# Key and query projections in fp32 with the weights standing, in a gated cross-attention block

**Trace summary.** One profiled execution on the slowest core, in us unless ns is written; L12 is line 12 of the kernel. 1 busy time (PEld: TensorE's weight loads), 2 busy tenths in 40 slices (PEclk: granted clock), 3 DMA queues, 4 the chain that ended last, 5 costly groups with the idle time before them and its releaser, 6 DMA issues.

```text
span 150.4 us, 2080 instructions; the slowest of 8 cores (145.6 to 150.4 us)
## 1 busy us (share of the span) xinstructions
PE 135.4 (90%) x692; PEld 106.3 (71%) x692; DVE 118.1 (79%) x130; ACT 106.7 (71%) x188; POOL 62.0 (41%) x46
## 2 busy tenths in 40 slices
PE   5288999899599999979998899999999997999992
PEld 5155556366287678758885688888878875889892
DVE  1159985539999977895999989969998968995472
ACT  3156777769538987689997894999799849994110
POOL 2006335534604251847995061008000992049630
PEclk9999999999959999999999999999999999999999
DMA  5799998799999999979892999999989999600002
GB/s 87 80 388 245 328 236 243 222 307 348 206 298 406 350 322 301 378 200 370 308 362 81 316 285 331 314 331 342 351 281 324 257 382 325 240 0 4 0 0 70
DMA packets 12252, 38.42 MB, mean 255 GB/s; under 512 B 1873, under 2 KB 2129, under 8 KB 9426
## 3 DMA queue, kind: packets, MB, share of 16 engines
q1 hardware_dynamic: 12240, 38.30, 80.4%
q10 hardware_dynamic: 2, 0.00, 0.0%
HBM read 38.03 MB, written 0.26 MB: 255 GB/s over the span
## 4 chain that ended last, share of the span: by engine, by line
issue 31%; DMA 25%; POOL 17%; PE 15%; SPq 6%; ACT 3%; DVE 2%; POOLq 0%; ACTq 0%; DVEq 0%
DMA stage<-weights_dram 25%; POOL w_lo L270 11%; POOL bias_mask L290 6%; SPq L213 5%; ACT w_hi L572 2%; DVE w_lo L737 1%; PE ps_out L370 1%; PE ps_out L378 1%; PE ps_out L372 1%; PE ps_pv L420 1%; PE ps_pv L425 1%; ACT k_t L582 1%; PE ps_s L410 1%; PE ps_v L347 1%; PE ps_v L346 1%
## 5 line engine op out<-in xcount | busy, mean ns | idle before, releaser
L737 DVE TENSOR_TENSOR w_lo<-stage,w_hi 128x2048 fp32r<-128x2048 f32 (+1 forms) x22 | 53.6, 2448 | 7.8 <-ACT w_hi L575 7.7
L575 ACT CAST w_hi<-stage 128x2048 fp32r<-128x2048 f32 x22 | 41.7, 1911 | 5.2 <-DMA stage<-weights_dram 4.8
L270 POOL TENSOR_TENSOR w_lo<-stage,w_hi 128x512 fp32r<-128x512 f32 x17 | 27.2, 1605 | 38.2 <-ACT w_hi L572 30.6
L726 DVE TENSOR_TENSOR w_lo<-stage,w_hi 128x512 fp32r<-128x512 f32 x30 | 28.5, 985 | 10.0 <-ACT w_hi L572 10.0
L290 POOL TENSOR_TENSOR bias_mask<-bias_stage,mask_add 128x512 f32<-128x512 f32 x8 | 18.5, 2311 | 33.0 <-DMA bias_stage<-bias_dram 33.0
L572 ACT CAST w_hi<-stage 128x512 fp32r<-128x512 f32 x40 | 23.6, 621 | 10.8 <-DMA stage<-weights_dram 10.5
L590 ACT ACTIVATE prob<-scores,neg_max 128x128 f32<-128x128 f32 x32 | 12.5, 392 | 4.2 <-DVE neg_max L750 4.2
L346 PE MATMUL ps_k<-w_hi,cx_hi_t 128*128 128x512 f32 x32 | 14.8, 463 | 0.2 <-ACT w_hi L572 0.2
L346 PE MATMUL ps_q<-w_hi,xn_hi_t 128*128 128x512 f32 x32 | 13.9, 435 | 0.7 <-ACT w_hi L572 0.6
L346 PE MATMUL ps_v<-w_hi,cx_hi_t 128*128 128x512 f32 x32 | 13.2, 414 | 0.0
L347 PE MATMUL ps_k<-w_hi,cx_lo_t 128*128 128x512 f32 x32 | 12.9, 402 | 0.0
(11 more groups left out here) (140 smaller groups left out, 243.9 us busy)
## 6 DMA issues: line engine op xcount, KB each, us to landing
stage<-weights_dram SPq DMA_DIRECT2D x22, 1024.0 KB, 11.6
stage<-weights_dram SPq DMA_DIRECT2D x40, 256.0 KB, 12.0
bias_stage<-bias_dram SPq DMA_DIRECT2D x8, 256.0 KB, 11.9
wf<-w_t_dram SPq DMA_DIRECT2D x4, 256.0 KB, 16.1
cx_stage_t<-ctx_t_dram SPq DMA_DIRECT2D x1, 256.0 KB, 3.3
x_tok<-x_dram SPq DMA_DIRECT2D x1, 256.0 KB, 7.5
lora_b_sb<-lora_bt_dram SPq DMA_DIRECT2D x1, 256.0 KB, 11.2
lora_a_t<-lora_a_dram SPq DMA_DIRECT2D x1, 256.0 KB, 11.9
```

What stands on the lines that cost most here:

```text
L270: g_.tensor_tensor(out=w_lo[:, n % RING, c, :], in0=stage[:, n % STAGES, c, :], in1=as_f32(w_hi[:, n % RING, c, :]), op=ALU.subtract).then ...
L575: a.copy(w_hi[:, n % RING, :, :], stage[:, n % STAGES, :, :]).then_inc(block_hi, 1)
L726: v.tensor_tensor(w_lo[:, n % RING, c, :], stage[:, n % STAGES, c, :], as_f32(w_hi[:, n % RING, c, :]), ALU.subtract).then_inc(block_split, 1)
L737: v.tensor_tensor(w_lo[:, n % RING, own, :], stage[:, n % STAGES, own, :], as_f32(w_hi[:, n % RING, own, :]), ALU.subtract).then_inc(block ...
```

**Starting point.**

| | before |
|---|---|
| median of three runs | 153.32 us (152.16 to 153.61) |
| span of the profiled execution, slowest core | 150.4 us |
| spans of the eight cores | 145.6 to 150.4 us |
| TensorE busy | 135.4 us, 90% |
| TensorE weight loads | 106.3 us, 71% |
| VectorE busy | 118.1 us, 79% |
| ScalarE busy | 106.7 us, 71% |
| GpSimd busy | 62.0 us, 41% |
| bytes moved by DMA | 38.42 MB, mean 255 GB/s |

**Reference program.**

```
x, y: 128 tokens x 512 per core;  ctx: 128 x 512;  32 heads of 128
y   = layernorm(x);  xn = rmsnorm(y) * ln_weight
q   = xn  @ w_q.T     k = ctx @ w_k.T     v = ctx @ w_v.T      (512 -> 4096 each)
s   = softmax(q k^T + position_bias, masked), per head, 128 x 128
x2  = x + tanh(g_xattn) * (y + concat(s v) @ w_out.T)          (4096 -> 512)
out = x2 + tanh(g_ffn) * (z @ W.T + bias + low-rank part of z),  z = layernorm(x2)
```

**Modification.** Keys and queries no longer go through the split. Their weight blocks stay in fp32 in the stage slot and are the standing operand of 16 fp32 matmuls of 128 token columns; the result is already in the transposed form, and one copy by ScalarE takes it out of PSUM. The transposes, the token-form copies and the shared turning bank go. Only v and o blocks are split, in halves of two chunks, with all of the second step on VectorE, and the ring of split blocks has two slots in place of four. There are nine stage slots in place of five; a slot of keys or queries comes free when TensorE is done with the block, a slot of values or output weights when it has been split. Four blocks in place of ten are loaded in chunks of 256 KiB. Keys have two PSUM banks and two copies in SBUF. The order of the stream and of all engines is new, the split of the feed-forward weights moves from GpSimd and the end of the kernel to VectorE and the loop, and 14 warming matmuls in place of 6 open the kernel.

```diff
+WARM_UP = 14
+STAGES = 9
+RING = 2
+CHUNKED = 4
...
-STREAM = [block for it in range(G + 2) for block in blocks_used(it)]
...
+STREAM = [("k", 0), ("k", 1), ("q", 0), ("v", 0), ("q", 1), ("v", 1), ("k", 2), ("o", 0), ("q", 2), ("v", 2), ("o", 1)]
+for _g in range(3, G):
+    STREAM += [("k", _g), ("q", _g), ("v", _g), ("o", _g - 1)]
+STREAM += [("o", G - 1)]
 PLACE = {block: n for n, block in enumerate(STREAM)}
-W_AFTER = [PLACE[block] for block in (("o", G - 3), ("v", G - 1), ("o", G - 2), ("o", G - 1))]
-def pool_chunk(n):
-    return NC - 2 if n < CHUNKED else NC - 1
-def his_through(n, chunks=NC):
-    return NC * n + chunks if n < CHUNKED else NC * CHUNKED + n - CHUNKED + 1
-def splits_through(n, chunks=NC):
-    return (NC - 1) * n + chunks - (chunks > pool_chunk(n)) if n < CHUNKED else (NC - 1) * CHUNKED + n - CHUNKED + 1
+SPLIT = [block for block in STREAM if block[0] in "vo"]
+NTH = {block: m for m, block in enumerate(SPLIT)}
...
-        k_tok, q_tok, v_tok = sb("k_tok", [P, GF]), sb("q_tok", [P, GF]), sb("v_tok", [P, GF])
-        k_t, q_t = sb("k_t", [P, HG * S]), sb("q_t", [P, HG * S])
+        v_tok = sb("v_tok", [P, GF])
+        k_t, q_t = sb("k_t", [P, 2, HG * S]), sb("q_t", [P, HG * S])
...
+                    before = STREAM[n - STAGES]
+                    if before[0] in "kq":
+                        sp.wait_ge(block_used, n - STAGES + 1)
+                    else:
+                        sp.wait_ge(half_split, 2 * NTH[before] + 2)
...
+            def turned(kind, g, bank, tokens):
                 n = PLACE[kind, g]
-                if g >= 1:
-                    pe.wait_ge(bank_read, g)
                 for c in range(NC):
-                    if (kind, g, c) == ("v", 0, 2):
-                        pe.wait_ge(xs_done, 1)
-                        turn(xs_tok, ps_x, x_turned)
-                    if n < CHUNKED or c == 0:
-                        pe.wait_ge(block_hi, his_through(n, c + 1))
-                    t.matmul(bank[:, :], l_hi[:, c, :], w_hi[:, n % RING, c, :], start=c == 0, stop=False)
-                    t.matmul(bank[:, :], l_lo[:, c, :], w_hi[:, n % RING, c, :], start=False, stop=False)
-                pool_last = [c for c in range(NC) if c != pool_chunk(n)] + [pool_chunk(n)]
-                for c in pool_last:
-                    if n < SHARED and c == pool_chunk(n):
-                        pe.wait_ge(pool_split, n + 1)
-                    elif n < CHUNKED or c == 0:
-                        pe.wait_ge(block_split, splits_through(n, c + 1))
-                    last = t.matmul(bank[:, :], l_hi[:, c, :], w_lo[:, n % RING, c, :], start=False,
-                                    stop=c == pool_last[-1])
+                    wait_block(pe, n, c)
+                    for j in range(HG):
+                        last = t.matmul(bank[:, head(j)], stage[:, n % STAGES, c, head(j)], tokens[:, c, :],
+                                        start=c == 0 and j == 0, stop=c == NC - 1, skip_group_check=True)
                 last.then_inc(block_used, 1)
...
+            def keys(g):
+                if g >= 2:
+                    pe.wait_ge(kt_ready, g - 1)
+                turned("k", g, ps_k[g % 2], cx_t)
+            def queries(g):
+                if g >= 1:
+                    pe.wait_ge(qt_ready, g)
+                turned("q", g, ps_q, xn_t)
...
+            def values(g):
+                m = NTH["v", g]
+                if g >= 1:
+                    pe.wait_ge(v_copied, g)
+                for c in range(NC):
+                    if c % 2 == 0:
+                        pe.wait_ge(half_hi, 2 * m + c // 2 + 1)
+                    t.matmul(ps_v[:, :], cx_hi[:, c, :], w_hi[:, m % RING, c, :], start=c == 0, stop=False)
+                    t.matmul(ps_v[:, :], cx_lo[:, c, :], w_hi[:, m % RING, c, :], start=False, stop=False)
+                for c in range(NC):
+                    if c % 2 == 0:
+                        pe.wait_ge(half_split, 2 * m + c // 2 + 1)
+                    last = t.matmul(ps_v[:, :], cx_hi[:, c, :], w_lo[:, m % RING, c, :], start=False, stop=c == NC - 1)
+                last.then_inc(block_used, 1)
...
+            pe.wait_ge(cx_in, 16)
+            keys(0)
             pe.wait_ge(ln_w_in, 16)
             t.matmul(ps_ln_w[:, :], ones[:, :], ln_w_row[:, :], start=True, stop=True).then_inc(ln_w_spread, 1)
+            keys(1)
+            pe.wait_ge(xs_done, 1)
+            turn(xs_tok, ps_x, x_turned)
...
-            for it in range(3, G - 1):
-                keys(it)
-                attend(it - 2)
-                turn_queries(it - 1)
-                queries(it)
-                score(it - 1)
-                turn_keys(it)
-                values(it - 1)
-                out_project(it - 2, range(HG)).then_inc(block_used, 1)
-                turn_probs(it - 1)
...
+            for g in range(3, G - 1):
+                keys(g)
+                turn_probs(g - 1)
+                queries(g)
+                attend(g - 1)
+                values(g)
+                score(g)
+                out_project(g - 1, range(HG)).then_inc(block_used, 1)
...
+            def hi(kind, g):
+                m, n = NTH[kind, g], PLACE[kind, g]
+                if m >= RING:
+                    act.wait_ge(block_used, PLACE[SPLIT[m - RING]] + 1)
+                for h in range(2):
+                    wait_block(act, n, 2 * h)
+                    wait_block(act, n, 2 * h + 1)
+                    a.copy(w_hi[:, m % RING, 2 * h:2 * h + 2, :],
+                           stage[:, n % STAGES, 2 * h:2 * h + 2, :]).then_inc(half_hi, 1)
+            def copy_kt(g):
+                act.wait_ge(block_used, PLACE["k", g] + 1)
+                if g >= 2:
+                    act.wait_ge(s_done, g - 1)
+                a.copy(k_t[:, g % 2, :], ps_k[g % 2][:, :]).then_inc(kt_ready, 1)
+            def copy_qt(g):
+                act.wait_ge(block_used, PLACE["q", g] + 1)
+                if g >= 1:
+                    act.wait_ge(s_done, g)
+                a.copy(q_t[:, :], ps_q[:, :]).then_inc(qt_ready, 1)
...
+            for g in range(3, G):
+                exps(g - 1)
+                hi("v", g)
+                copy_kt(g)
+                copy_pt(g - 1)
+                hi("o", g - 1)
+                copy_qt(g)
+                attended_hi(g - 1)
+                if g < G - 1:
+                    copy_v(g)
+                if 4 <= g:
+                    ffn_hi(g - 4)
...
+            def lo(kind, g):
+                m, n = NTH[kind, g], PLACE[kind, g]
+                for h in range(2):
+                    dve.wait_ge(half_hi, 2 * m + h + 1)
+                    v.tensor_tensor(w_lo[:, m % RING, 2 * h:2 * h + 2, :], stage[:, n % STAGES, 2 * h:2 * h + 2, :],
+                                    as_f32(w_hi[:, m % RING, 2 * h:2 * h + 2, :]), ALU.subtract).then_inc(half_split, 1)
...
+            for g in range(3, G):
+                softmax_out(g - 1)
+                lo("v", g)
+                lo("o", g - 1)
+                attended_lo(g - 1)
+                softmax_in(g)
+                if 4 <= g:
+                    ffn_lo(g - 4)
```

More of the change, by code:

```diff
@@ L138, in gated_block @@
         rstd, rms = norm_out[:, 0:1], norm_out[:, 1:2]
-        ps_k, ps_q, ps_v, ps_turn, ps_s, ps_pt, ps_pv, ps_out = (
-            ps(n) for n in ("ps_k", "ps_q", "ps_v", "ps_turn", "ps_s", "ps_pt", "ps_pv", "ps_out"))
+        ps_k0, ps_k1, ps_q, ps_v, ps_s, ps_pt, ps_pv, ps_out = (
+            ps(n) for n in ("ps_k0", "ps_k1", "ps_q", "ps_v", "ps_s", "ps_pt", "ps_pv", "ps_out"))
+        ps_k = (ps_k0, ps_k1)
         ps_x, ps_low = ps_s, ps_out
@@ L155, in gated_block @@
         out_stored = sem("out_stored")
-        block_hi, block_split, pool_split, block_used = (
-            sem(n) for n in ("block_hi", "block_split", "pool_split", "block_used"))
+        half_hi, half_split, block_used = sem("half_hi"), sem("half_split"), sem("block_used")
         ln_w_zeros, ln_w_spread = sem("ln_w_zeros"), sem("ln_w_spread")
@@ L193, in gated_block, with wait_block @@
         halves = (slice(0, D // 2), slice(D // 2, D))
+        def wait_block(engine, n, c):
+            if n < CHUNKED:
+                engine.wait_ge(first_in[n][c], 16)
+            else:
+                engine.wait_ge(stage_in[n % STAGES], landed(n))
         @block.sync
@@ L261, in _ @@
             pool.wait_ge(consts, 2)
[L263 to L273, removed]
             pool.wait_ge(norm_in_ready, 1)
@@ L277, in _ @@
                              op=ALU.pow).then_inc(norm_out_ready, 1)
-            for n in range(1, PLACE["q", 1]):
-                share(n)
             pool.wait_ge(mask_in, 16)
@@ L292, in bias_and_mask @@
                                  op=ALU.add).then_inc(bm_ready, 1)
[L294 to L308, removed]
-                bias_and_mask(g)
+            for g in range(G):
+                bias_and_mask(g)
+                if g == 3:
+                    pool.wait_ge(lora_in, 48)
```

(157 more changed lines are left out.)

208 lines of the change are left out of this document (45 added, 163 removed).

**Estimate beforehand.** TensorE was taken as the bound: a start of about 8 us, 120 us of work and 2 to 4 us of waits give 131 us; 10 us behind and 2.9 us above the span make about 143.5 us, range 139 to 150.

**After the run.** The kernel now needs 1.6% more time.

| | before | after |
|---|---|---|
| time | 153.32 us (152.05 to 154.05) | 155.22 and 155.44 us |
| ratio after / before | | 1.016 (95% interval 1.010 to 1.023) |
| span of the profiled execution, slowest core | 150.4 us | 153.0 us |
| TensorE busy / weight loads | 135.4 / 106.3 us | 137.4 / 125.3 us |
| VectorE, ScalarE, GpSimd busy | 118.1, 106.7, 62.0 us | 82.9, 72.0, 21.2 us |

The kernel became 1.6% slower (1.3% by the two columns' times alone), where 6% faster was forecast. All that was to be unloaded is unloaded: VectorE has 35 us less to do, ScalarE 35 us, GpSimd 41 us. The time did not follow.

The account below looks back on a forecast made before the run.

Parts of the forecast that it names:

- 26 us of start and stalls: Up to the last output projection's end at 140.6 us: some 26 us not TensorE work; stalls behind the start nearly vanish.
- The price of the new form: Each of 16 key and query projections: 3.56 us on TensorE against 3.21 us before, 5.6 us more in all.
- The early stalls: Early windows, 199 and 257 GB/s: five slots wait for splitting; after, a start of about 8 us plus 2 to 4 us.
- The end of the stream: Load stream: 3.0 MB there at 15 us, the other 35.4 MB at 330 GB/s take 107 us, ending at 122 us.
- The tail from the last block to the last output projection: Behind the stream's end at 122 us: the last block's split and product end near 127 us.
- TensorE as the bound behind the start: Up to the last output projection: 120 us of TensorE work sets the end, 131 us with start and waits; DMA weaker.
- The way to the slower side: Stalls come from fixed orders and stay; 5.6 us of fp32 work is added, 159 us; slower by over 1%: 0.08.

**Why the forecast failed.**

The kernel got slower, from 153.3 to 155.3 us (ratio 1.016, 95% interval 1.010 to 1.023), where 143.5 us was forecast. The main cause: the new form of the key and query projections gives TensorE 5.8 us more work, and only 3 us of the 26 us of start and stalls that were to pay for it went, as 21 of them lie in the first 50 us, where the landing of the blocks sets the pace and the lighter splitting changed little; behind them TensorE and the load stream bind at the same place.

- **The price of the new form: right.** A projection as 16 fp32 matmuls was put at 3.56 us against 2.85 us and 0.36 us of transposes. It measures 3.57 us. The work up to the last output projection rose from 114.4 to 120.2 us, forecast 114 to 120.
- **The early stalls: the step that failed.** The prediction blamed the slow early windows on five slots that wait for the splitting, and put the start and the early waits at 10 to 12 us, and with them all that is not work. On the slowest cores TensorE lost 21 us before the end of the first output projection in the kernel before, and 22 us after (19.0 and 18.7 us in the mean of the cores). Of the 22 us after, 8.6 lie ahead of the first projection, where 8 were forecast; the waits behind it cost 13 us and not 2 to 4. With five slots instead of nine in the changed kernel, the first output projection starts at 45.0 us in the mean of the cores, against 44.8 us. With 7.1 us of TensorE's early work left out, the kernel is 0.2 us shorter: 4.3 us of the cut became idle time and most of the rest went into a lower clock. What is short there is delivery: in the windows from 15 to 30 us the DMA engines move 258 GB/s after and moved 257 before (291 and 274 in the mean of the cores), and on the slowest core ScalarE begins to round the value block that ends TensorE's second wait within 0.1 us of its landing. Part of the shortfall is named: the loads of two gates, 4 bytes to each of 128 partitions, leave the DMA engines at a share of 0.47 for 3 us and 0.65 for the next 3, and the kernel without them is 1.5 us shorter. Not all of it is delivery: the first output block lands at 41.0 us and its product starts at 47.2 us, as its split and 2 us of VectorE's other work stand in between, 6.1 to 6.4 us on each core. That order and the rest of the slow start were not tried. A rate of 330 GB/s from a late window was carried to the start, where no row showed it.
- **The end of the stream: forecast 122 us, measured 128.0 us** on the slowest core (before: 130.8 us). 122 us lies between the eighth (120.9 us) and the ninth (123.0 us) of the 16 DMA engines to deliver their shares. The block counts as landed with the last one. On that core the quickest engine was 13 us ahead of the last. Nine slots in place of five bring the first engine's share 7.0 us earlier in the mean of the cores, and the last one's 1.6 us.
- **The tail from the last block to the last output projection: forecast 5 us, measured 15.2 us on the slowest core, 14.1 us in the mean, where it was 9.5 us before.** The new order of the stream has the last keys and queries only five and four blocks from the end, seven and six before, so scores, softmax, values and two output projections of the last group all lie behind them. The last scores started 4.6 us ahead of the last landing before, and start 1.8 us behind it after. With 7.1 us of late work left out, TensorE is no longer full and the tail is still 12.4 us.
- **TensorE as the bound behind the start: right, but not alone.** On the slowest core it is never idle between 50 and 127 us. But with 7.1 us of its late work left out the kernel took 152.7 to 156.3 us; with 2 MiB of late loads left out instead 155.9 us; with both left out 148.9 us (mean spans of the cores 149.48, 149.73 and 143.94 us, against 150.45 us with nothing left out). The second bound is the landing of the last but one block: with the late work left out, the last scores start 2.7 us behind it on all eight cores, and in the changed kernel itself already on four of them. Late stalls of 5 us did go, down to 1 us (4.9 to 1.8 us in the mean). They stay low with five slots as well (2.2 us), so the slots are not the reason; how much of it is the splitting and how much the new order was not tried.
- **The way to the slower side was named, and too dear**: that the stalls come from the fixed orders and all stay, 159 us. Of 26 us not spent on work, 3 us went, so 5.8 us of added work came out as 2.6 us of the slowest span and 2.0 us of time.

Which engine's fixed order binds the last landing to the end is shown in part only. ScalarE rounds the last but one output block ahead of the copy of the last queries; with this turned round, and 7.1 us of late work left out, the kernel took 156.8 us, and the softmax waited behind VectorE's split of the same block; part of that loss is clock, as TensorE's matmuls behind its wait of 2.33 us for the softmax started 0.43 us apart. An order in which neither engine holds that block ahead of the softmax was not tried.

**What to carry to other kernels.**

A change that unloads engines off the path and loads the one on it has to be paid from that engine's idle time, so first ask of each idle stretch what ends it, and only count those that the change touches: here 21 of 26 us lay in a start that lighter splitting left as it was. Take a stream's rate from the stretch where it will be needed, and its end from the slowest of the DMA engines; the deeper queue here moved the first engine by 7.0 us and the last by 1.6 us. And when taking away the presumed bound brings nothing, take away two at once before giving up either: a two by two of cuts shows bounds that coincide, which no single cut can. Look at the clock and at all cores in each of them: a cut can be paid back by a lower clock, and here four cores hung on one bound and four on the other.

**What the runs showed of the hardware.**

- Two loads of 512 bytes, 4 bytes for each partition, opened a hole in a stream that was full behind them: a DMA share of 0.47 and 0.65 over 6 us, 0.99 and 1.03 without them. Five of the eight cores show one, and none without the loads.
- The 16 DMA engines of one core do not keep step. Over 38 MB the last block's parts arrived over 7.8 us (mean of the cores) with nine blocks in flight, 2.4 us with five.
- Taking work from TensorE can take its clock. With half of the key and query matmuls of groups 4 and 5 left out it waited 3.15 us for a copy, and the granted clock in the 4 us behind was 0.58, mostly the lower of its two levels, 1.2 and 2.4 GHz; matmuls started 0.43 us apart, not 0.23. With half of those of groups 0 and 1 left out the clock was 0.66 and 0.70 from 20 to 40 us. The changed kernel has the same at its first output projection, after a wait of 2.24 us, but not behind its wait of 2.60 us at 35.04 us, where matmuls start 0.24 us apart:

```profile
45.00:48.00 3.00, 0.82 (x2) 0.72 (x3) 2.09 (x4) 1.44 (x7) 0.12 (x1) 0.89 1.06 346
48.00:51.00 3.00, 3.00 (x9) 2.32 (x8) 2.72 (x4) 2.57 (x5) 1.16 (x1) 0.54 0.90 295
```

The Trainium skill, "TensorE: Matmul & The Clock Gate", section "HAM oscillation — how this bites in real kernels", tells of a kernel whose TensorE falls back to the cold clock in every one of its waits for a load. The waits of 3.15 and 2.24 us agree with it in that the lower clock followed, though they ended with a copy by ScalarE and a subtraction by VectorE; behind the wait of 2.60 us it did not.
